# Splitting the first graph's weights across three engines, from four staging places

**Profiler page.** The page is one execution under the profiler, slowest core; times in us unless marked ns, Lnnn a source line. Parts: engine busy times, 40 slices in busy tenths (PEclk is TensorE's granted clock), DMA queues, the critical chain, the costliest instruction groups (busy, mean ns, idle before and its releaser), DMA issues.

```text
span 3111.8 us, 58284 instructions
## 1 busy us (share of the span) xinstructions
PE 2959.5 (95%) x19084; PEld 2499.3 (80%) x19084; DVE 2748.2 (88%) x6556; ACT 2426.8 (78%) x5031; POOL 2070.7 (67%) x1415
## 2 busy tenths in 40 slices
PE   5999999999999999999999999999999999999995
PEld 4788888888888888888888888888888888888874
DVE  5898998988999998998989999889999989989884
ACT  4877888777887777887777877778887778877774
POOL 2567676667776667766667766677766667766664
PEclk8999999999999999999999999999999999999997
DMA  3666666666666666766666766566766666665654
GB/s 129 210 213 232 227 240 217 219 216 233 226 239 222 208 227 225 243 230 216 213 224 221 248 223 221 211 228 232 244 222 217 220 224 223 244 225 211 221 208 159
DMA packets 306413, 685.39 MB, mean 220 GB/s; under 512 B 56896, under 2 KB 90432, under 8 KB 273344
## 3 DMA queue, kind: packets, MB, share of 16 engines
q1 hardware_dynamic: 306112, 681.68, 63.2%
HBM read 375.40 MB, written 306.18 MB: 219 GB/s over the span
## 4 chain that ended last, share of the span: by engine, by line
PE 57%; DVE 20%; DMA 8%; issue 6%; ACT 4%; POOL 4%; SPq 1%; ACTq 0%; POOLq 0%; DVEq 0%
PE R_bank L646 32%; PE O_bank L735 10%; PE S_bank L716 8%; DVE blocked L1033 4%; PE L_bank L646 4%; DMA turned_lo_prob<-scratch 3%; DVE alpha L958 3%; PE L_bank L637 3%; DVE qk_pair L930 3%; DVE prob L1013 2%; DMA scratch<-blocked 2%; DVE scale_cols L919 2%; POOL o_half L1087 2%; DVE o_half L1041 2%; DVE stats L913 1%
## 5 line engine op out<-in xcount | busy, mean ns | idle before, releaser
L1093 POOL TENSOR_TENSOR turned_lo_prob<-turned_lo_prob,turned_hi_prob 128x1024 fp32r<-128x1024 f32 x512 | 1251.9, 2462 | 551.8 <-ACT turned_hi_prob L764 549.4
L852 ACT ACTIVATE prob<-prob,small_cols 128x512 f32<-128x512 f32 x1024 | 729.4, 714 | 172.6 <-DVE r_cols L1022 157.2
L1033 DVE STREAM_TRANSPOSE blocked<-prob 128x512 f32<-128x512 f32 x1024 | 696.5, 694 | 61.1 <-ACT prob L852 39.7
L1013 DVE CUSTOM_DVE_ANT_0 prob<-S_bank,mask 128x512 f32<-128x512 f32 x1024 | 675.5, 683 | 15.0 <-PE S_bank L716 10.1
L764 ACT ACTIVATE turned_hi_prob<-turned_lo_prob 128x1024 fp32r<-128x1024 f32 x512 | 534.9, 1052 | 50.5 <-DMA turned_lo_prob<-scratch 40.1
L735 PE MATMUL O_bank<-turned_hi_prob,v_st 128*128 128x256 f32 x2048 | 519.5, 291 | 44.1 <-DVE o_half L1041 23.3
L735 PE MATMUL O_bank<-turned_lo_prob,v_st 128*128 128x256 f32 x2048 | 505.5, 284 | 0.0
L735 PEld LDWEIGHTS O_bank<-turned_hi_prob,v_st 128*128 128x128 f32 x2048 | 393.0, 192 | 92.1 <-POOL turned_lo_prob L1093 66.3
L716 PE MATMUL S_bank<-qk_pair 64*128 64x512 f32 x3072 | 435.5, 411 | 12.9 <-DVE qk_pair L930 8.7
L646 PE MATMUL R_bank<-wv,x1T 128*128 128x256 f32 x3072 | 419.4, 287 | 15.6 <-DVE v_st L909 15.6
L646 PEld LDWEIGHTS R_bank<-wv,x1T 128*128 128x128 f32 x3072 | 383.1, 189 | 34.7 <-DVE v_st L909 22.5
(11 more groups left out here) (90 smaller groups left out, 4494.5 us busy)
## 6 DMA issues: line engine op xcount, KB each, us to landing
scratch<-blocked SPq DMA_DIRECT2D x256, 1024.0 KB, 4.4
turned_lo_prob<-scratch SPq DMA_DIRECT2D x256, 1024.0 KB, 5.6
tokens<-xT SPq DMA_DIRECT2D x128, 256.0 KB, 5.8
tokens<-x SPq DMA_DIRECT2D x128, 256.0 KB, 3.1
r_wide<-r_scratch SPq DMA_DIRECT2D x512, 64.0 KB, 3.2
out<-tokens SPq DMA_DIRECT2D x128, 256.0 KB, 4.3
r_scratch<-r_cols SPq DMA_DIRECT2D x256, 16.0 KB
tokens<-adj SPq DMA_DIRECT2D x1, 1024.0 KB, 6.4
```

The costliest lines, as they stand in the source:

```text
L852: act.activation(prob_tile(R, s), prob_tile(R, s), ACT.Exp, bias=negmax[:, slot:slot + 1], scale=-1.0, accum_out=psum_row[:, ph % 2, j:j + ...
L1013: dve.tensor_tensor_reduce(prob_tile(R, s), score_bank(R, s)[:, :], mask[:, s % 8 // 2, :], -SCALE, HUGE, ALU.add, ALU.min, negmax[:, slot ...
L1033: dve.transpose(blocked[:, ph % 2, :, :, 2 * (s % 2) + s % 4 // 2, :].rearrange("p d c i -> p c d i"), prob_tile(R, s).rearrange("p (d c i ...
L1093: pool.tensor_tensor(lo_ap, lo_ap.bitcast(F32), turned_hi_prob[:, 2 * a:2 * a + 2, :, :].bitcast(F32), ALU.subtract).then_inc(p_lo, 1)
```

**Starting point.**

- time, median of 3 runs: 3111.64 us (3110.63 to 3115.23)
- the profiled execution, its own time: 3113.64 us
- its span in the profile: 3111.8 us
- TensorE busy: 2959.5 us, 95%
- VectorE, ScalarE, GpSimd busy: 88%, 78%, 67%
- TensorE busy in 0 to 10, 10 to 20, 20 to 30, 30 to 40 us: 0.00, 5.25, 3.04, 3.22 us
- TensorE busy in 40 to 50, 50 to 60, 60 to 70, 70 to 80 us: 7.57, 5.71, 8.59, 9.78 us
- granted clock in the same eight stretches: 1.00, 1.00, 0.77, 0.50, 0.88, 0.80, 0.86, 1.00

**Reference program.**

```python
# layer 0: graph attention, W is 512x256, adj is 512x512, x is 32x512x512
h = jnp.einsum('bnf,fo->bno', X, W)
att_self = jnp.einsum('bno,od->bnd', h, a[0])
att_neigh = jnp.einsum('bno,od->bnd', h, a[1])
e = jax.nn.leaky_relu(att_self + jnp.swapaxes(att_neigh, 1, 2), 0.2)
e = e + NEG * (1.0 - adj)[None, :, :]
out = jnp.einsum('bij,bjo->bio', jax.nn.softmax(e, axis=-1), h)
x = _layernorm(x + jnp.concatenate([out, h], axis=-1), axis=-1)
# layer 1: attention of 8 heads, width 64, under the same mask
q = split_heads(h @ Wq.T + bq)
k = split_heads(h @ Wk.T + bk)
v = split_heads(h @ Wv.T + bv)
scores = jnp.einsum('bhqd,bhkd->bhqk', q, k) * scale
scores = jnp.where(mask, -jnp.inf, scores)
out = jnp.einsum('bhqk,bhkd->bhqd', jax.nn.softmax(scores, axis=-1), v)
out = out.transpose(0, 2, 1, 3).reshape(b, n, D_MODEL) @ Wo.T + bo
x = _layernorm(x + out, axis=-1)
```

**Modification.** It acts on the start and the prologue. The four weights get a staging place each: tokens[1], the first half of blocked, its second half, and tokens[2] after the mask. The low parts of Wq, Wo and of the columns of W, and the four tiles of the mask, go from VectorE to GpSimd; the low parts of the first graph's input tiles go from GpSimd to VectorE. W is split in two parts, its 256 columns as they arrive and the two computed columns later. A copy of a few elements stands first on ScalarE. The lists of steps are put in another order, the folded bias goes through O_bank late in the prologue, and the semaphores of the splits become one for each weight. The diff is cut to its core.

```diff
 SCALAR_START = (
     "A0 A1 A2 A3 B0 B1 B2 B3",
-    "w0 w1",
 )
 VECTOR_START = (
-    "B0 B1 B2 B3 w0 w1",
-)
-GPSIMD_START = (
-    "A0 A1 A2 A3",
-)
+    "A0 A1 A2 A3 B0 B1 B2 B3",
+    "X0 X1 X2 X3",
+)
+GPSIMD_START = ()
 TENSOR_PROLOGUE = (
     "N C0 C1 D0 C2 D1 C3 D2",
-    "D3 bb E0 E1 V0 E2 V1 E3",
-    "B0 q4 k4 V2 scores scores B1 scores",
-    "V3 B2 q1 B3 scores",
+    "D3 E0 E1 V0 E2 E3 V1 q4",
+    "k4 B0 V2 scores B1 scores scores V3",
+    "B2 bb B3 q1 scores",
 )
 SCALAR_PROLOGUE = (
-    "bb N pre0 pre1 A0 aexp0 pre2 aexp1",
-    "C0 pre3 w2 C1 aexp2 aexp3 C2 w3",
-    "C3 lap0 E0 lap1 E1 lap2 lap3 evV0",
-    "E2 evV1 E3 B0 A1 evQ4 exp exp",
-    "B1 A2 evV2 exp evV3 exp A3 B2",
-    "B3 exp exp",
+    "N pre0 pre1 pre2 aexp0 aexp1 C0 pre3",
+    "C1 aexp2 aexp3 C2 w2 C3 w0 w1",
+    "w3 lap0 lap1 E0 E1 lap2 lap3 evV0",
+    "E2 E3 evV1 bb A0 evQ4 A1 B0",
+    "B1 A2 exp exp evV2 evV3 B2 A3",
+    "exp exp exp exp B3",
 )
 VECTOR_PROLOGUE = (
-    "red0 red1 red2 C0 red3 C1 evD0 w2",
-    "C2 lst0 evD1 C3 w3 bb evD2 lst1",
-    "lst2 evD3 lst3 lrs bw E0 E1 E2",
-    "E3 evV0 evV1 evQ4 B0 reduce reduce reduce",
-    "B1 vt vt reduce evV2 evV3 reduce vt",
-    "B2 inv reduce vt B3",
+    "red0 red1 red2 C0 red3 C1 evD0 C2",
+    "evD1 lst0 C3 evD2 lst1 lst2 evD3 lst3",
+    "lrs w2 E0 E1 evV0 E2 E3 w1",
+    "evV1 evQ4 B0 reduce reduce bb B1 vt",
+    "vt reduce reduce evV2 evV3 B2 vt vt",
+    "reduce reduce inv bw B3",
 )
 GPSIMD_PROLOGUE = (
-    "A0 lrs bo0 bo1 bo2 bo3 A1 A2",
-    "A3",
+    "lrs w0 w3 A0 A1 A2 A3 bo0",
+    "bo1 bo2 bo3",
 )
 SP_PROLOGUE = (
-    "ld0 ld1 ld2 ld3 rs sv",
+    "ld0 ld1 ld2 ld3 sv rs",
...
+DVE_WEIGHTS = (1, 2)
...
+        def weight_stage(j):
+
+            if j % 2 == 1:
+                return (blocked[:, 0, :, :, :, :].rearrange("p d c j i -> p (d c j i)").rearrange("p (c n) -> p c n", c=C),
+                        tokens[2][:, :, :])[j // 2]
+            return (tokens[1][:, :, :],
+                    blocked[:, 1, :, :, :, :].rearrange("p d c j i -> p (d c j i)").rearrange("p (c n) -> p c n", c=C))[j // 2]
...
-                    sp.wait_ge(w_lo, 4)
+                    sp.wait_ge(w_lo[4], 1)
+                elif R is prologue:
+                    sp.wait_ge(w_lo[1], 1)
...
+            sp.dma_start(tokens[2][:, :, :].bitcast(I32), adj.rearrange("(t p) k -> p t k", p=P)).then_inc(adj_loaded, 16)
+
+            def load_weight(j, w):
+                sp.dma_start(weight_stage(j), w.rearrange("(c p) n -> p c n", p=P)).then_inc(w_loaded[1 + j], 16)
+
+            load_weight(2, WvT)
+            load_weight(0, WqT)
+            for i in range(T):
+                load_tokens(start, i)
+            sp.wait_ge(w_lo[0], 2)
+            load_weight(1, WkT)
+            sp.wait_ge(mask_built, 1 + T)
+            load_weight(3, WoT)
             sp.dma_start(bo_wide[:, :], bo.partition_broadcast(P)).then_inc(small_loaded, 16)
             for dst, src in ((bq_col, bq), (bk_col, bk), (bv_col, bv)):
                 sp.dma_start(dst[:, :], src).then_inc(small_loaded, 16)
-            sp.dma_start(tokens[2][:, :, :].bitcast(I32), adj.rearrange("(t p) k -> p t k", p=P)).then_inc(adj_loaded, 16)
-
-
             for i in range(T):
-                load_tokens(start, i)
-            for j, w in enumerate((WqT, WkT, WvT, WoT)):
-                if j == 0:
-                    sp.wait_ge(mask_built, 1 + T)
-                else:
-                    sp.wait_ge(w_lo, j)
-                place = tokens[2][:, :, :] if j % 2 == 0 else stage().rearrange("p (c n) -> p c n", c=C)
-                sp.dma_start(place, w.rearrange("(c p) n -> p c n", p=P)).then_inc(w_loaded[1 + j], 16)
-                if j == 1:
-                    for i in range(T):
-                        load_turned(prologue, i)
...
-                    pe.wait_ge(solo_done, R.nx(len(SOLO), 4))
+                    if not R.prologue:
+                        pe.wait_ge(solo_done, R.nx(len(SOLO), 4))
...
+                    if R.prologue and i == 4:
+                        pe.wait_ge(w_lo[1] if kind == "q" else w_lo[2], 1)
...
-                        pe.wait_ge(w_lo, 4)
+                        pe.wait_ge(w_lo[3], 1)
...
-                    pe.wait_ge(w_lo, 5)
+                    pe.wait_ge(w_lo[4], 1)
                     pe.wait_ge(bias_lo, 1)
-                    project(S_bank[2][:, :], lambda s, c: oT[:, s, c, 0:P], lambda m, c: wo[:, m, c, :], bias_mm)
+                    project(O_bank[:, :], lambda s, c: oT[:, s, c, 0:P], lambda m, c: wo[:, m, c, :], bias_mm)
...
+                if g == 0 and R.k == 0:
+                    pe.wait_ge(bias_done, 1)
...
+            act.wait_ge(mask_built, 1)
+            act.activation(a_sum[:, :], minus_half[:, :], ACT.Copy).then_inc(act_ready, 1)
             act.wait_ge(w_loaded[0], 16)
+            split_hi(w0[:, HI, :, 0:F1], w_stage()[:, :, 0:F1], w_hi[0])
             act.wait_ge(wa_done, 2 * C)
-            split_hi(w0[:, HI, :, :], w_stage(), w_hi)
-            act.wait_ge(small_loaded, SMALL)
+            split_hi(w0[:, HI, :, F1:F1 + 2], w_stage()[:, :, F1:F1 + 2], w_hi[0])
...
+                if kind == "A" and R is start:
+                    dve.wait_ge(turned_hi, R.n2(4, i + 1))
+                    split_lo(turned_part(R, "A", i, LO), tokens[R.buffer(2)][:, i, :].rearrange("p (c t) -> p c t", c=C),
+                             turned_part(R, "A", i, HI), turned_lo)
+                if kind == "X" or kind == "B" and R is not start:
                     t_ap = tokens[R.buffer(2)][:, i, F1:D]
                     dve.wait_ge(x_loaded[i], R.n2(16, 16))
-                    dve.tensor_tensor(t_ap, solo_home(R, name)[:, 0:F1], t_ap, ALU.add).then_inc(solo_done, 1)
+                    dve.tensor_tensor(t_ap, solo_home(R, f"B{i}")[:, 0:F1], t_ap, ALU.add).then_inc(solo_done, 1)
...
+                    if R is prologue:
+                        dve.wait_ge(mask_built, 2 + i)
...
-                    dve.wait_ge(w_hi, 2 + i)
-                    place = (tokens[2][:, :, :], stage().rearrange("p (c n) -> p c n", c=C))[i % 2]
-                    split_lo(w[:, LO, :, :], place, w[:, HI, :, :], w_lo)
+                    if i in DVE_WEIGHTS:
+                        dve.wait_ge(w_hi[1 + i], 1)
+                        split_lo(w[:, LO, :, :], weight_stage(i), w[:, HI, :, :], w_lo[1 + i])
...
-            dve.wait_ge(w_hi, 1)
-            split_lo(w0[:, LO, :, :], w_stage(), w0[:, HI, :, :], w_lo)
-            dve.wait_ge(adj_loaded, 16)
-            for t in range(T):
-                dve.tensor_scalar(turned_keys(mask[:, t, :]), by_key_place(tokens[2][:, t, :].bitcast(I32)), 0.0, MASKED,
-                                  ALU.is_equal, ALU.mult).then_inc(mask_built, 1)
-            dve.wait_ge(small_loaded, SMALL)
+            dve.wait_ge(w_hi[0], 2)
+            split_lo(w0[:, LO, :, F1:F1 + 2], w_stage()[:, :, F1:F1 + 2], w0[:, HI, :, F1:F1 + 2], w_lo[0])
...
+                if kind == "w" and i not in DVE_WEIGHTS:
+                    w = (wq, wk, wv, wo)[i]
+                    pool.wait_ge(w_hi[1 + i], 1)
+                    pool.tensor_tensor(w[:, LO, :, :], weight_stage(i), w[:, HI, :, :].bitcast(F32),
+                                       ALU.subtract).then_inc(w_lo[1 + i], 1)
+                if kind == "A" and R is not start:
...
+            pool.wait_ge(w_hi[0], 1)
+            pool.tensor_tensor(w0[:, LO, :, 0:F1], w_stage()[:, :, 0:F1], w0[:, HI, :, 0:F1].bitcast(F32),
+                               ALU.subtract).then_inc(w_lo[0], 1)
+            pool.wait_ge(adj_loaded, 16)
             pool.wait_ge(mask_built, 1)
+            for t in range(T):
+                pool.tensor_scalar(turned_keys(mask[:, t, :]), by_key_place(tokens[2][:, t, :].bitcast(I32)), 0.0, MASKED,
+                                   ALU.is_equal, ALU.mult).then_inc(mask_built, 1)
```

More of the change, by code:

```diff
@@ L390, in graph_layers @@
         w_loaded = [sem(f"w_loaded{i}") for i in range(5)]
+        act_ready = sem("act_ready")
         adj_loaded, a_loaded, small_loaded = sem("adj_loaded"), sem("a_loaded"), sem("small_loaded")
         ident_built, mask_built = sem("ident_built"), sem("mask_built")
-        w_hi, w_lo = sem("w_hi"), sem("w_lo")
+        w_hi, w_lo = [sem(f"w_hi{i}") for i in range(5)], [sem(f"w_lo{i}") for i in range(5)]
         ring_mm, ring_done = sem("ring_mm"), sem("ring_done")
@@ L597, in _ @@
                 sp.dma_start(dst[:, :], src).then_inc(small_loaded, 16)
-            sp.dma_start(tokens[2][:, :, :].bitcast(I32), adj.rearrange("(t p) k -> p t k", p=P)).then_inc(adj_loaded, 16)
             for i in range(T):
-                load_tokens(start, i)
-            for j, w in enumerate((WqT, WkT, WvT, WoT)):
-                if j == 0:
-                    sp.wait_ge(mask_built, 1 + T)
-                else:
-                    sp.wait_ge(w_lo, j)
-                place = tokens[2][:, :, :] if j % 2 == 0 else stage().rearrange("p (c n) -> p c n", c=C)
```

(31 more changed lines are left out.)

**After the run.** New time over old: 0.9973, so close to no change.

The kernel after the change takes 3104.05 us (median of 20 runs, 3098.11 to 3113.37) against 3113.47 us for the kernel before (20 runs, 3108.35 to 3119.30). The ratio is 0.9973, with a 95% interval of 0.9965 to 0.9980: faster by about 9 us. The profiled execution after took 3108.20 us with a span of 3106.4 us, 5.4 us less than the profiled execution before; it is one of the slower of its 20 runs.

The account below looks back on a forecast made before the run. A chain that runs once, from W to the first scores, was taken to bound the kernel where the change acts. Scores about 17 us earlier, less 1 to 3 us for the folded bias, gave 3096 us, range 3088 to 3105.

Parts of the forecast that it names:

- the order of ScalarE's list: Prologue: weight splits moved behind the softmax; the neighbour terms' copy at about 20.5 us instead of 30.79, some 10 us gained in all.
- the neighbour terms would come 4 us earlier: First graph's projections on TensorE, said to be paced by GpSimd's input splits: terms near 19 to 20 us, from 23.8.
- the estimated 0.7: Low parts of the input tiles, moved to VectorE: 0.7 us each, against 1.65 us each on GpSimd.
- 6 us less from the copy to the first normalised tile: Copy to layer norm's first tile: 18 us instead of 24.2, as low parts of Wv, Wo and the bias leave VectorE.
- three weight splits that enter on ScalarE: Copy to first normalised tile: three splits of 1.91 us each enter on ScalarE, counted within the 18 us.
- the stretch from there to the first scores: First normalised tile to first scores: left at 20.35 us, Wq's low part on GpSimd hiding behind the turned tiles.
- 1 to 3 us given back among the scores: Folded bias, now among the scores, gives back 1 to 3 us on TensorE.
- the way to a slower kernel: GpSimd's mask conversion at 10 us a tile: softmax waits some 24 us, time about 3120 us; slower by over 0.2%: chance 0.02.

**Why the prediction was right in direction and about double in size.**

The forecast was 3096 us, 15.6 us under the 3111.64 us of three runs before the change; the measured median is 3104.05 us, near the upper end of the range of 3088 to 3105, and the gain is about 9 us (a ratio of 0.9973, 0.9965 to 0.9980). That it would be faster, and by which step, was right. The first scores came 9.0 us earlier, though, where about 17 were forecast: two terms of the sum were too large, and one taken as unchanged grew.

- **The main cause, as forecast: the order of ScalarE's list.** The prediction said that the copy of the neighbour terms stood ready behind two weight splits and their loads, and would follow the terms at once. It did: 24.38 us instead of 30.79, while the terms themselves came at 23.69 and 23.83. With all four weight loads held back as late as before the change, and the order kept new, the kernel still took 3105.93 us. With these late loads and the two splits put ahead of the copy again, it took 3114.42 us, the time of the kernel before (a ratio of 0.9999, 0.9990 to 1.0007). So the order is worth 8.5 us, and without it the other parts of the change come to nothing in sum: in that run they still saved 3.0 us from the copy to the first normalised tile, but the copy came 0.9 us later than before the change, and 3.7 us were lost behind the tile. Early loads are not needed for the gain. Whether they would save part of it with the old order, and whether the new order would do with the two staging places of before, was not tried.

- **Failed: the neighbour terms would come 4 us earlier, since the input's low parts paced the projections.** In the profiled execution they came 0.1 us earlier; in four variants of the kernel after, which start like it or only load the weights later, 1.4 to 2.2 us. The prediction saw 1.65 us for a low part on GpSimd and took it as the pace of the four projections. It was TensorE's lower clock. These are the stretches of the kernel before over its projections: length, busy time and count of matmuls, of weight loads, then VectorE, ScalarE, GpSimd, granted clock, DMA share, GB/s.

```profile
16.00:18.00 2.00, 2.00 (x11) 2.00 (x11) 2.00 (x2) 0.29 (x1) 2.00 (x3) 1.00 0.59 180
18.00:20.00 2.00, 2.00 (x17) 2.00 (x17) 2.00 (x3) 0.48 (x2) 1.51 (x1) 1.00 0.61 185
20.00:22.00 2.00, 2.00 (x19) 2.00 (x18) 2.00 (x10) 0.39 (x1) 0.00 (x0) 1.00 0.73 183
```

TensorE waited for the first low part, up to 14.75 us, and then for none: it did 11 matmuls in 2 us, and later 19 (why the clock reads 1.00 here is told at the end). After the change the slow part went on until about 20 us, though the last low part was done at 16.68. With 97 transposes on TensorE ahead of the projections that ended next to the first of them, the 48 matmuls took 6.00 us; without, 8.58 us from the same start. The prediction also missed that W's columns would come later. VectorE's first reduction took 1.62 us, where the seven behind it take 0.42, and ended at 8.44 us, just after GpSimd's new split of W (5.82 to 8.16 us). The reductions ended near 11.7 us instead of 9.8, so moving W's split off the path gave back almost 2 us at once: ScalarE's input splits began at 11.87 us instead of 12.13. And VectorE's low parts took 1.04 us each on average, not the estimated 0.7; the first took 1.45 with GpSimd's conversion of the mask beside it.

- **Failed in part: 6 us less from the copy to the first normalised tile.** It is 20.7 us instead of 24.2, so 3.5 us less. Of the missing 2.5 us, 2 are one operation: GpSimd's power of four columns took 3.00 us instead of 1.02, because VectorE's low part of Wv (2.29 us), which the prediction had leave this stretch, was put right behind VectorE's scales and ran beside it. With that low part moved one step further on, the operation took 1.04 us and the normalised tile followed VectorE's scales by 1.43 us instead of 3.40. The time did not fall, as TensorE then waited 2.12 us for the moved split. The prediction also counted three weight splits that enter on ScalarE; it is two, those of Wq and Wk, as those of Wv and Wo stood there before. They did not hold the tile: the last of the four ended at 42.61 us, and the tile waited for GpSimd until 45.07.

- **Roughly right: the stretch from there to the first scores.** It took 21.3 us where 20.35 had been carried over, so 0.9 us more.

- **Right in size, reason not shown: 1 to 3 us given back among the scores.** From the first scores to the node attention of the second graph it takes 36.8 us instead of 34.45, so 2.4 us are given back, 2.05 of them ahead of the second graph's neighbour terms (15.17 us instead of 13.12). The prediction charged the bias projection of 2.8 us. It is the one thing that TensorE does there and did not do there before (2.96 us), and after the change TensorE has no pause in this part. But with eleven of the bias's twelve matmuls left out the part was 1.4 us longer, not shorter: TensorE waited 2.20 us for the low part of the fourth input tile instead, and its next query projection took 4.29 us instead of 2.96 at a granted clock of 0.66. Before the change a query projection filled this wait; now the bias fills it, and the query projection comes behind. Whether the time comes back with the query projection put into the wait again was not tried, so what the 2.4 us are due to stays open.

- **Did not come: the way to a slower kernel.** The prediction named a conversion of the mask on GpSimd at 10 us a tile. It took 2.42 to 2.74 us a tile and ended at 22.24 us, ahead of the first softmax reduction at 25.76 us. It held up nothing there.

The terms, as measured in the profiled executions: 0.1 (terms), 6.3 (copy behind them), 3.5 (to the normalised tile), less 0.9 (to the scores) and less 2.4 (behind them), which makes 6.6 us at the node attention of the second graph. That is inside the interval of the ratio, which reaches from about 6 to 11 us.

**What to carry to other kernels.**

An engine here works off its list in order, so a short step on the chain that stands behind long steps waits for them and for their loads, 8.5 us in this case: put what is needed late behind the chain first, and then see whether earlier loads are worth anything. Here they were not, though the four places for them stayed in place. Ahead of shifting work between VectorE and GpSimd, look at what the other one does in the same microseconds; a step of four columns took three times as long beside a split of 2048. Before a pace is put down to the engine that feeds TensorE, compare the length of its weight loads there with the same loads in a busy stretch.

**What the runs showed of the hardware.**

VectorE and GpSimd held each other up, in some pairs of operations until the other one had ended. The first reduction on VectorE began anywhere from 5.96 to 6.82 us in the runs, and ended at 8.4 us each time, about 0.3 us behind GpSimd's split of W; the other way round, GpSimd's four columns ended at 44.75 us, 0.9 us behind VectorE's split (43.87 us). The Trainium skill, SBUF — State Buffer, section "SBUF: two separate sides", says that the two engines share a pair of ports, and that whichever starts first, a VectorE operation with two inputs in SBUF, the on-chip memory, or a GpSimd operation that reads from it, has the pair for its whole length while the other waits. For these pairs the traces agree: VectorE's operation has two such inputs in both, and the operation that came second ended 0.3 and 0.9 us behind the first. For GpSimd's conversion of the mask they do not. This is the start of the run in which all weight loads came late and the order stayed new:

```profile
11.37 2.61 POOL L1177 TENSOR_SCALAR mask<-tokens 128x512 bf16<-128x512 int32 x1 [3.23 <-DMA tokens<-adj]
...
12.60 0.68 DVE L925 TENSOR_TENSOR x1T<-tokens,x1T 128x512 fp32r<-128x512 f32 x1
...
13.20 0.68 DVE L925 TENSOR_TENSOR x1T<-tokens,x1T 128x512 fp32r<-128x512 f32 x1
```

Two low parts of the input, with two such inputs each, began and ended inside the conversion of one tile, in 0.68 us each; the first low part of the profiled execution after took 1.45 us beside the same conversion. So a wait for the whole of the other operation is not the rule in this case, and the measurement decides.

In this case the column of the granted clock does not show TensorE's pace ahead of the column's first change. Here it stands, after the change, over the projections (columns as in the view of stretches above):

```profile
16.00:18.00 2.00, 2.00 (x11) 2.00 (x11) 1.17 (x3) 0.38 (x1) 2.00 (x2) 1.00 1.05 394
18.00:20.00 2.00, 2.00 (x11) 2.00 (x11) 0.00 (x0) 0.35 (x1) 2.00 (x2) 1.00 0.97 298
20.00:22.00 2.00, 2.00 (x19) 2.00 (x18) 0.79 (x3) 0.41 (x2) 2.00 (x1) 1.00 0.97 374
```

And the lengths of the same instructions, shortest, median and longest in ns:

```profile
L656 PEld LDWEIGHTS S_bank<-w,x1T x48: 187/329/334, 14.1 to 22.3; 128*128 128x128 f32 x48
L656 PE MATMUL S_bank<-w,x1T x48: 278/416/554, 14.1 to 22.4; 128*128 128x258 f32 x48
```

The column says 1.00 throughout, but TensorE did 11 matmuls in 2 us and then 19, and most weight loads took 329 ns where the shortest took 187. The same two paces show with 64 transposes put ahead of the projections, which ended 3.35 us before them: 11 matmuls in 2 us (16 to 18 us) where the column read 0.50, the lower level of 1.2 GHz, and 19 in 2 us where it then read 1.00. TensorE had done nothing before 14.1 us in the kernel after, and with 97 transposes, right up to the projections, the slow part was gone: no weight load took over 193 ns.
